# The v projection kept in two PSUM banks, its product with f2 on VectorE, f1 by relu and exp, and a new stage order

**Profiler page.** The page is one execution under the profiler, slowest core; times in us unless marked ns, Lnnn a source line. Parts: engine busy times, 40 slices in busy tenths (PEclk is TensorE's granted clock), DMA queues, the critical chain, the costliest instruction groups (busy, mean ns, idle before and its releaser), DMA issues.

```text
span 162.8 us, 1927 instructions
## 1 busy us (share of the span) xinstructions
PE 136.2 (84%) x521; PEld 92.8 (57%) x521; DVE 139.3 (86%) x311; ACT 93.1 (57%) x184; POOL 95.3 (59%) x97
## 2 busy tenths in 40 slices
PE   6999997699883698599596639999992799999981
PEld 6964443273550363264262639986781678888871
DVE  3688999999999999999999999849989436888773
ACT  3348779494771791873836541789661346644750
POOL 2005078969383573655689599599939953300760
PEclk9999999999999789869999975999999569999999
DMA  4980000000000000000000000000000000000066
GB/s 122 363 322 0 2 0 0 4 2 0 0 0 0 0 0 2 0 2 0 0 4 0 0 0 0 0 4 0 2 2 0 0 0 0 0 4 0 0 258 258
DMA packets 2890, 5.50 MB, mean 34 GB/s; under 512 B 448, under 2 KB 448, under 8 KB 2880
## 3 DMA queue, kind: packets, MB, share of 16 engines
q1 hardware_dynamic: 2880, 5.38, 9.1%
HBM read 3.28 MB, written 2.10 MB: 33 GB/s over the span
## 4 chain that ended last, share of the span: by engine, by line
DVE 37%; PE 30%; issue 15%; POOL 13%; ACT 2%; DVEq 1%; POOLq 0%
PE bank L873 6%; POOL xn L264 6%; DVE bb L598 6%; DVE num L617 6%; PE bank L869 5%; PE bank L870 5%; DVE aa L608 5%; DVE st L534 4%; POOL h_lo L252 4%; DVE er L590 4%; PE bank L765 3%; DVE f L584 3%; DVE pp L576 2%; PE bank L845 2%; DVE mv L538 2%
## 5 line engine op out<-in xcount | busy, mean ns | idle before, releaser
L796 PE MATMUL bank<-hh,w_now 128*128 128x512 f32 x48 | 26.6, 637 | 0.0
L797 PE MATMUL bank<-hh,w_prev 128*128 128x512 f32 x48 | 25.7, 617 | 0.0
L213 POOL TENSOR_TENSOR f<-pp 128x512 f32<-128x512 f32 x8 | 10.9, 1367 | 24.0 <-DVE pp L576 23.8
L264 POOL TENSOR_SCALAR xn<-xs,nm,rs 128x128 f32<-128x128 f32 x32 | 23.1, 735 | 2.5 <-DVE rs L697 2.5
L860 PEld LDWEIGHTS bank<-wo_gT,num 128*128 128x128 f32 x64 | 16.0, 326 | 7.3 <-POOL num L243 4.3
L229 POOL TENSOR_TENSOR num<-num,aa 128x512 f32<-128x512 f32 x7 | 11.0, 1569 | 15.7 <-DVE aa L608 15.7
L818 PE MATMUL bank<-pp,minus_ident 128*128 128x512 f32 x16 | 9.5, 676 | 11.6 <-DVE f L584 11.5
L860 PE MATMUL bank<-wo_gT,num 128*128 128x128 f32 x64 | 15.7, 393 | 4.1 <-POOL num L243 4.1
L797 PEld LDWEIGHTS bank<-hh,w_prev 128*128 128x128 f32 x48 | 9.7, 201 | 12.6 <-issue 12.6
L252 POOL TENSOR_TENSOR h_lo<-h,h_hi 128x512 fp32r<-128x512 f32 x8 | 11.4, 1420 | 9.1 <-ACT h L380 9.1
L534 DVE BATCH_NORM_STATS2 st<-xs 128x6 f32<-128x128 f32 x64 | 13.7, 274 | 0.7 <-DMA xs<-x 0.7
(11 more groups left out here) (121 smaller groups left out, 336.3 us busy)
## 6 DMA issues: line engine op xcount, KB each, us to landing
xs<-x SPq DMA_DIRECT2D x8, 256.0 KB, 5.6
out<-xs SPq DMA_DIRECT2D x8, 256.0 KB, 2.0
w_ffn<-ffn_w SPq DMA_DIRECT2D x1, 512.0 KB, 5.3
w_att<-att_w SPq DMA_DIRECT2D x1, 384.0 KB, 3.8
w_att<-att_w SPq DMA_DIRECT2D x1, 256.0 KB, 4.2
cols<-small SPq DMA_DIRECT2D x1, 7.0 KB, 1.6
```

Source lines behind the costliest of these rows:

```text
L264: last = g.tensor_scalar(xn2[:, k, j * C:(j + 1) * C], xs[:, c, j * C:(j + 1) * C], nm2[:, c, j:j + 1], rs2[:, c, j:j + 1], ALU.add, ALU.mult)
L796: t_.matmul(bank[:, :], w_now[:, n, :], hh[:, m, o + 1:o + 1 + NT], start=True, stop=False)
L797: t_.matmul(bank[:, :], w_prev[:, n, :], hh[:, m, o:o + NT], start=False, stop=True).then_inc(S[done], 1)
```

**Old kernel.**

| | before |
|---|---|
| time, median of 3 runs (lowest to highest) | 164.33 us (163.35 to 164.59) |
| span of the profiled execution | 162.8 us |
| busy over the span | TensorE 136.2 us (84%), VectorE 139.3 us (86%), ScalarE 93.1 us (57%), GpSimd 95.3 us (59%) |
| busy in the 12 us from 58 to 70 us | TensorE 9.38, VectorE 11.90, ScalarE 6.95, GpSimd 7.09 us |
| granted TensorE clock in that stretch | 0.93 of full speed |
| busy in the 12 us from 106 to 118 us | TensorE 11.62, VectorE 9.59, ScalarE 9.61, GpSimd 12.00 us |
| chain that ended last | VectorE 37%, TensorE 30%, issue 15%, GpSimd 13% |

**Reference program.**

```python
w, u = -exp(time_decay), time_first
h  = layernorm(x) * (1 + ca) + sa               # ca, sa, ...: one column per sequence
k, v = xk @ Wk.T, xv @ Wv.T                     # xk, xv, xr: mixes of h with the token before
sr = sigmoid(xr @ Wr.T)
for each token t:                               # WKV, by channel
    q  = max(p, u + k);  e1 = exp(p - q); e2 = exp(u + k - q)
    y  = (e1 * a + e2 * v) / (e1 * b + e2)
    q2 = max(p + w, k);  f1 = exp(p + w - q2); f2 = exp(k - q2)
    a, b, p = f1 * a + f2 * v, f1 * b + f2, q2
x = x + ga * ((sr * y) @ Wo.T)
h = layernorm(x) * (1 + cb) + sb
# then a gated recurrence over the 4 sequences (sigmoid, sigmoid, tanh), and
# x = x + gb * tanh(h @ wo.T + c @ uo.T + bo)
```

**Change tried.** VectorE's weighting stage and the new product f2*v read v straight from PSUM, where it has two banks in turn, so ScalarE's copy goes away. f2*v leaves GpSimd. f1 was exp(p(t-1) - p(t) + w) with a difference on GpSimd; it is now exp(-relu(k - p(t-1) + |w|)), of which ScalarE does both steps, from k's bank after minus p was added. GpSimd keeps three operations per chunk: logs, num and y. The order and the leads of all four pipelines are set anew.

```diff
@@ -103,7 +104,6 @@
         guess_l = sb("guess_l", [P, N // 2 - 1, J])
         y2_l = sb("y2_l", [P, N // 2 - 1, J])
         xn1 = sb("xn1", [P, RING, J * C])
-        vs = sb("vs", [P, RING, NT])
         er = sb("er", [P, RING, NT])
         f1 = sb("f1", [P, RING, NT])
         f2 = sb("f2", [P, RING, NT])
@@ -123,8 +123,9 @@
 
         banks = [ctx.enter_context(nc.psum_tensor(f"bank{i}", [P, NT], F32)) for i in range(8)]
 
-        T1_PS, K_PS, V_PS, R_PS, WO_PS, T2_PS = banks[0], banks[1:3], banks[3], banks[4], banks[5], banks[6:8]
-        MOD_PS, WOG_PS = banks[6], banks[7]
+        T1_PS, K_PS, R_PS, WO_PS, T2_PS = banks[0], banks[1:3], banks[4], banks[5], banks[6:8]
+        V_PS = [banks[7], banks[3]]
+        MOD_PS, WOG_PS = banks[6], banks[6]
 
         G_PS = [banks[1:4], [banks[0], banks[4], banks[5]]]
         UOC_PS, OT_PS = banks[1], banks[6:8]
...
@@ -205,22 +206,6 @@
                 for k in range(2):
                     g.memset(tile[:, k, 0:1], 0.0).then_inc(S["edges_set"], 1)
 
-            def d1(c):
-
-                k, (m, o) = c % RING, at(c)
-                after(pool, "p_ready", c)
-                after(pool, "a_ready", c, RING)
-                g.tensor_tensor(f1[:, k, :], pp[:, m, o:o + NT], pp[:, m, o + 1:o + 1 + NT],
-                                ALU.subtract).then_inc(S["d1_ready"], 1)
-
-            def f2v_(c):
-
-                k = c % RING
-                after(pool, "f2_ready", c)
-                after(pool, "v_ready", c)
-                after(pool, "a_ready", c, RING)
-                g.tensor_tensor(f2v[:, k, :], f2[:, k, :], vs[:, k, :], ALU.mult).then_inc(S["f2v_ready"], 1)
-
             def num_(c):
 
                 k, (m, o) = c % RING, at(c)
@@ -242,7 +227,7 @@
                 after(pool, "rg_ready", c)
                 g.tensor_tensor(num[:, k, :], num[:, k, :], den[:, k, :], ALU.mult).then_inc(S["y_ready"], 1)
 
-            pipeline((y, -4), (d1, -2), (logs, -3), (num_, -3), (f2v_, -2),
+            pipeline((y, -5), (logs, -3), (num_, -3),
                      ends=dict(num_=N - 1, logs=N - 1, y=N - 1))
 
             def h2_low(c):
...
@@ -313,18 +298,27 @@
                              T1_PS[:, :].rearrange("q (j p) -> q p j", j=J), ACT.Identity,
                              scale=mod(CA, c // CPB), bias=mod(SA, c // CPB)).then_inc(S["h_ready"], 1)
 
-            def evac_v(c):
-                k = c % RING
-                after(act, "v_done", c)
-                after(act, "wv_ready", c, RING)
-                after(act, "f2v_ready", c, RING)
-                a.copy(vs[:, k, :], V_PS[:, :]).then_inc(S["v_ready"], 1)
-
             def exp_r(c):
                 k = c % RING
                 after(act, "r_done", c)
                 after(act, "logs_ready", c, RING)
                 a.activation(er[:, k, :], R_PS[:, :], ACT.Exp, scale=-1.0).then_inc(S["er_ready"], 1)
+
+            def rise(c):
+
+                k = c % RING
+                after(act, "minus_p_done", c)
+                after(act, "a_ready", c, RING)
+                after(act, "b_ready", c, RING)
+                if c == 0:
+                    act.wait_ge(S["decay_exp"], 1)
+                a.activation(f1[:, k, :], K_PS[c % 2][:, :], ACT.Relu, bias=w_abs[:, 0:1]).then_inc(S["rise_ready"], 1)
+
+            def exp_f1(c):
+
+                k = c % RING
+                after(act, "rise_ready", c)
+                a.activation(f1[:, k, :], f1[:, k, :], ACT.Exp, scale=-1.0).then_inc(S["f1_ready"], 1)
 
             def exp_f2(c):
 
@@ -339,14 +333,6 @@
                 after(act, "den_ready", c, RING)
                 after(act, "wv_ready", c, RING)
                 a.activation(ev[:, k, :], K_PS[c % 2][:, :], ACT.Exp, bias=col(FIRST)).then_inc(S["e_ready"], 1)
-
-            def exp_f1(c):
-
-                k = c % RING
-                after(act, "d1_ready", c)
-                if c == 0:
-                    act.wait_ge(S["w_ready"], 1)
-                a.activation(f1[:, k, :], f1[:, k, :], ACT.Exp, bias=w_col[:, 0:1]).then_inc(S["f1_ready"], 1)
 
             def ln_r(c):
                 k = c % RING
@@ -388,8 +374,8 @@
                 after(act, "lnvar2", c)
                 a.activation(rs2[:, c, :], lv2[:, c, :], ACT.Exp, scale=-0.5).then_inc(S["rstd2_ready"], 1)
 
-            pipeline((exp_f1, -2), (rstd1, 0), (exp_r, -2), (exp_rg, -3), (exp_e, -2), (norm1, 0), (ln_r, -2),
-                     (ln_den, -2), (rstd2, -6), (evac_v, -1), (evac_h, 0), (exp_f2, -1),
+            pipeline((rstd2, -8), (exp_f1, -2), (exp_r, -2), (rstd1, 0), (norm1, 0), (ln_den, -2), (ln_r, -2),
+                     (exp_f2, -1), (evac_h, 0), (rise, -1), (exp_e, -1), (exp_rg, -2),
                      ends=dict(rstd2=N // 2))
 
 
...
-                after(dve, "d1_ready", c, 2 * CPB)
                 after(dve, "minus_p_done", c, 2 * CPB)
                 if c % CPB == 0:
 
@@ -580,9 +565,18 @@
 
                 k, (m, o) = c % RING, at(c)
                 after(dve, "p_ready", c)
-                after(dve, "f2v_ready", c, RING)
+                after(dve, "a_ready", c, RING)
+                after(dve, "b_ready", c, RING)
                 v.tensor_tensor(f2[:, k, :], K_PS[c % 2][:, :], pp[:, m, o + 1:o + 1 + NT],
                                 ALU.subtract).then_inc(S["d2_ready"], 1)
+
+            def f2v_(c):
+
+                k = c % RING
+                after(dve, "f2_ready", c)
+                after(dve, "v_done", c)
+                after(dve, "a_ready", c, RING)
+                v.tensor_tensor(f2v[:, k, :], f2[:, k, :], V_PS[c % 2][:, :], ALU.mult).then_inc(S["f2v_ready"], 1)
 
             def cap_r(c):
...
@@ -612,9 +606,9 @@
 
                 k = c % RING
                 after(dve, "e_ready", c)
-                after(dve, "v_ready", c)
+                after(dve, "v_done", c)
                 after(dve, "wo_done", c, RING)
-                v.scalar_tensor_tensor(out=num[:, k, :], in0=ev[:, k, :], scalar=CAP, in1=vs[:, k, :],
+                v.scalar_tensor_tensor(out=num[:, k, :], in0=ev[:, k, :], scalar=CAP, in1=V_PS[c % 2][:, :],
                                        op0=ALU.min, op1=ALU.mult).then_inc(S["wv_ready"], 1)
 
...
@@ -657,15 +651,14 @@
                 after(dve, "rg_ready", N - 1)
                 v.tensor_tensor(num[:, k, :], num[:, k, :], den[:, k, :], ALU.mult).then_inc(S["last_y"], 1)
 
-            pipeline((stats1, 0), (scan_a, -3), (stats2, -5), (minus_mean1, 0), (scan_b, -2), (cap_r, -2), (run_max,
-                     -1), (den_, -2), (residual, -4), (d2, -1), (weigh_v, -2),
-                     ends=dict(scan_a=N - 1, scan_b=N - 1, cap_r=N - 1, den_=N - 1, weigh_v=N - 1, residual=5, stats2=4))
+            pipeline((stats1, 0), (f2v_, -2), (scan_b, -2), (minus_mean1, 0), (cap_r, -2), (den_, -2),
+                     (run_max, -1), (weigh_v, -2), (d2, -1), (scan_a, -2), (residual, -4), (stats2, -6),
+                     ends=dict(scan_a=N - 1, scan_b=N - 1, cap_r=N - 1, den_=N - 1, residual=5, stats2=4))
 
             scan_b(N - 1)
             cap_r(N - 1)
             residual(N - 3)
             den_(N - 1)
-            weigh_v(N - 1)
             last_logs()
             scan_a(N - 1)
...
@@ -802,8 +793,9 @@
                 project(c, 0, K_PS[c % 2], "k_done")
 
             def project_v(c):
-                after(pe, "v_ready", c, 1)
-                project(c, 1, V_PS, "v_done")
+                after(pe, "f2v_ready", c, 2)
+                after(pe, "wv_ready", c, 2)
+                project(c, 1, V_PS[c % 2], "v_done")
 
             def project_r(c):
                 after(pe, "er_ready", c, 1)
...
@@ -861,7 +857,8 @@
                                      start=True, stop=True)
                 last.then_inc(S["wo_done"], 1)
 
-            pipeline((project_out, -4), (project_v, -1), (turn1, 0), (project_r, -1), (minus_p, -1), (project_k, 0),
+            pipeline((project_out, -4), (turn1, 0), (minus_p, -1), (project_r, -1), (project_k, 0),
+                     (project_v, 0),
                      ends=dict(project_out=N - 2))
 
```

More of the change, by code:

```diff
@@ L69, in adaln_rwkv_block_kernel @@
         w_col = sb("w_col", [P, 1])
+        w_abs = sb("w_abs", [P, 1])
         w_full = sb("w_full", [P, NT])
@@ L137, in adaln_rwkv_block_kernel @@
                  "lnvar1 rstd1_ready nr1_ready xn1_half xn1_ready t1_done h_ready k_done v_done r_done p_start "
-                 "p_ready d1_ready d2_ready minus_p_done f1_ready f2_ready e_ready v_ready er_ready erc_ready "
+                 "p_ready d2_ready minus_p_done rise_ready f1_ready f2_ready e_ready er_ready erc_ready "
                  "b_ready f2v_ready a_ready den_ready wv_ready num_ready lr_ready ld_ready logs_ready rg_ready "
@@ L285, in _ @@
             a.activation(silu_e[:], cols[:, COND:COND + B], ACT.Exp, scale=-1.0).then_inc(S["silu_exp"], 1)
-            a.activation(w_col[:], col(DECAY), ACT.Exp).then_inc(S["decay_exp"], 1)
```

(14 more changed lines are left out.)

**Predicted.** VectorE was taken to bound the pipeline over the chunks, GpSimd then TensorE the second half, which keeps its length. Full ticks give 7 us, early ticks and drain 1 or so: 164.3 minus 8.3, about 156.0 us, range 151.0 to 161.0.

**Outcome.** The edit saved 6.3% of the run time.

The changed kernel took 153.89 us (median of 4 runs, 152.86 to 155.88) against 164.04 us before on the same chip. The ratio is 0.937, with a 95% interval of 0.932 to 0.942: faster by 6.3%, some 10 us. Some executions of one kernel come out some 2% longer than its fastest, and the ratios, though not the medians, leave them out; the traced execution of the v part alone is such a one (its first difference starts at 16.30 us, some 3 us late), so its trace is used only for durations and for intervals inside the pipeline.

The account below looks back on a forecast made before the run.

Parts of the forecast that it names:

- VectorE sets the pace in the pipeline over the chunks: Pipeline over the chunks: VectorE is the bound, busy 11.90 of 12 us from 58 to 70 us; one tick takes 12.07 us.
- The term for the full ticks: Four full ticks of the chunk pipeline: each gains 1.3 to 2.2 us, taken as 1.8, 7 us in all.
- the small term for the rest: Early, less disturbed ticks and a shorter drain of the chunk pipeline: another 1 us or so gained.
- its rival: Scan of b waits for f1's ring, 2 us in each of eight ticks: about 167 us; slower by over 1%: 0.05.
- the slow scan of b beside GpSimd's product y: VectorE's scan of b takes 1.27 us in an early tick, 2.37 us beside GpSimd's product for y.
- The 0.32 us that it took for an undisturbed cap: VectorE's cap of r: 0.32 us undisturbed, then 1.42 us, read as slowing over SBUF operands.
- The PSUM terms: VectorE's weighting falls from 1.56 to about 0.7 us, new f2*v costs about 0.68 us: together a gain of 0.2 us.
- 2.2 us of mutual slowing: Per tick, VectorE and GpSimd slow each other on SBUF operands by 2.2 us, seen in scan of b and cap of r.

Follow-up runs that it names:

- the v part alone: The kernel before with v in two PSUM banks, weighting from PSUM and f2*v on VectorE, f1 and the other stages' order as before: 157.53 us, ratio 0.962.

**Why the prediction was right, and where its terms were off.**

The forecast was 156.0 us with a range of 151 to 161; the kernel took 153.89 us against 164.04. Direction and range held, and so did the mechanism: VectorE sets the pace in the pipeline over the chunks, and part of its busy time was waiting for GpSimd over operands in SBUF. The term for the full ticks was too small, the small term for the rest came out near by parts of opposite sign, and the waits for f1, which it had as its rival, did cost something.

**The main cause.** In the kernel before, VectorE instructions with operands in SBUF lost time when they met a GpSimd instruction that was reading SBUF: the one waited for the other, and the wait counts as busy. The change takes two of GpSimd's five operations per chunk away, gives VectorE's weighting a PSUM operand, and places the three that remain mostly beside instructions with a PSUM operand. Shown directly: with two spare additions per chunk put on GpSimd in its idle time, on whose results nothing waits, and VectorE's list of work left as changed, the kernel took 164.1 us, and the pipeline from the first to the last k-minus-p difference took 74.28 us, against 66.13 us with the change and 74.22 us before it. Two spare fills in the same place, which read nothing, left it at 155.12 us and the pipeline at 65.72 us; they are shorter than the additions, but a scan of b right beside them kept its 1.28 us. In the trace of the spare additions a product of only 128x4 elements ended at 61.95 us, with the additions' end at 61.94 us. The section "Who interferes with whom" of the Trainium skill's page "SBUF — State Buffer" has the second of the two to issue block fully until the first ends.

**VectorE sets the pace in the pipeline.** This was read from 11.90 busy us of 12 between 58 and 70 us, and it held: with the change VectorE is busy 11.86 us of the same 12. That the stretch looks as full as before does not mean that it does the same work: a tick there, from one k-minus-p difference to the next, is 9.3 to 9.5 us long instead of 12.1 to 12.8.

**Which GpSimd instruction held up which.** The forecast put the slow scan of b beside GpSimd's product y. By the trace of the kernel before f2*v, then GpSimd's, held it up (its end at 73.47 us, the scan's 1.08 us later); y waited for the scan in its turn, and the cap of r, VectorE's minimum on r, waited for y. The 0.32 us that it took for an undisturbed cap is that instruction's piece of the chain; the instruction itself lasted 0.40 us in that tick.

**The PSUM terms.** The weighting was put at about 0.7 us with v in PSUM and f2*v on VectorE at 0.68 us; they measure 0.665 and 0.654 us. In the means the gain of 0.76 us on the one and the cost of the other nearly cancel (8 x 0.1 us), as the forecast had it. The weighting's excess was of the same kind as the rest, as far as the end times tell: beside GpSimd's logs it ended 0.54 us after them. The v part alone, in the old order, gave 157.53 us, with the untouched cap of r down from 1.27 to 0.78 us in the mean.

**Mis-sized: the full ticks.** Half to nearly all of 2.2 us of mutual slowing was to go, 1.8 us per tick and 7 us over four ticks. Nearly all of it went: the scan of b fell from 2.37 to 1.29 us and the cap from 1.42 to 0.42 us in a full tick, 2.1 us together. The four last ticks gave 9.3 us, and not evenly: the first three 2.6 to 3.5 us each, above the 2.2 us that the forecast allowed, and the fourth 0.1 us, having been only 9.5 us long before. Part of this is stages that moved: the second-norm statistics come one tick later. The scan of a kept some of the slowing and grew from 1.27 to 1.42 us in the mean.

**Near by luck: the early ticks and the drain.** Together they were to gain another 1 us or so, and with the start they gained 0.8 us. But the first two ticks lost 2.7 us, and the third tick, the start, and the stretch from the last difference to the end gave back 1.5, 0.4 and 1.6 us. In the first two ticks VectorE's idle time rose from 0.8 to 3.3 us, and most of it is the scan of b waiting for f1. That is the ring that the forecast named as its strongest rival, from the k-minus-p difference through TensorE, relu and the exponentials to the next scan of b:

```profile
27.60 1.28 DVE L592 TENSOR_TENSOR_SCAN bb<-f,bb 128x512 f32<-128x512 f32 x1 [1.57 <-ACT f L321]
```

This is the changed kernel's timeline. The two early waits are 1.28 and 1.57 us; all such waits sum to 4.3 us over four chunks, where the rival had 2 us in each of eight ticks. In the ticks between 41 and 70 us f1 comes in time. The new ring through PSUM and relu is not the whole reason: with f1's difference put back on GpSimd and the rest kept, the two early waits still were 0.79 and 0.94 us and the two ticks 19.5 us long, against 19.7 with the whole change and 17.0 before. What both kernels share, the new stage order with f2*v on VectorE, is the likely reason; this was not separated. The 167 us given for the rival does not follow from its terms either: 16 us of waits less the 8.3 us that contention was to return makes 172 us, and 180 if the waits come on top of that return.

**What the f1 part is worth.** With f1's difference put back on GpSimd and the rest of the change kept, all waits for f1 shrank to 1.7 us and yet the kernel took 158.24 us, since the scans of a and b grew by 4.1 us together. That is no better than the v part alone in the old order (157.53 us): in these runs the new stage order shows no gain as long as f1's difference stays on GpSimd. Whether the order is needed once both parts are in was not tried.

**What to carry to other kernels.**

When one engine is busy all the time, compare the same instruction's duration in different ticks before counting its work: here a cap that takes 0.40 us in one tick and 1.43 us in the next is waiting, and the profile books that as busy. Then ask which GpSimd instruction ends with it. Work moved off an engine that looks idle half the time can pay more than the work itself costs where it lands, here 10 us for two GpSimd operations per chunk, the new order and v in PSUM; moving the collision to another place, as when y alone was put earlier on GpSimd in the kernel before, gave about 1 us.

**What the runs showed of the hardware that was not expected.**

A tiny instruction can wait as long as a large one: with spare additions on GpSimd a VectorE product over 128x4 elements took 0.90 us, and about 0.14 us without them. GpSimd loses too: its y took 1.75 us in the mean before and 1.28 us after, for the same 128x512 elements. And fills on GpSimd, 0.99 us for two, passed beside a scan with two SBUF operands that kept its 1.28 us.
